# Adding the output bias of two attentions on GpSimd instead of VectorE

## The chip, the cores and the metric

The kernel runs on one core of one Trainium2 chip. The metric is the device time of one execution, in microseconds (us); the median of the runs is compared. The core's engines work side by side, each in the order of its own instruction stream, and wait for each other at semaphores: PE (TensorE; its weight loads are shown as PEld), DVE (VectorE), ACT (ScalarE), POOL (GpSimd) and SP (SyncE, which here only issues DMAs).

## The reference, cut to what matters

Four blocks follow each other on x of shape (8, 256, 256), in float32, each with its residual sum: a cross-attention, a stack of six layers, a second cross-attention of the same form with other weights, and a feed-forward block. The change touches the two cross-attentions (16 heads of 16 columns):

```python
x = x + attention(layernorm(x), ctx, ctx)
...
Q, K, V = query @ Wq + bq, key @ Wk + bk, value @ Wv + bv
scores = einsum(Q, K) / sqrt(16)
attn = softmax(scores)
out = einsum(attn, V)
return out @ Wo + bo
```

`bo` is the output bias: 256 numbers, added to every row of the attention's output. The stack that follows the first attention reads layernorm(x) of the sum.

## The kernel before, in words

`attend_phase` (from L1085) is written out once for the first attention (`first` is true, its tiles are called a_...) and once for the second (`first` is false, tiles c_...). The work is tiled by sample (8 of them, m = 0 to 7; 256 rows as two tiles of 128 partitions, so a sample of x is 128x512 in the resident array `y`) and within a sample by pairs of heads: 8 pairs a sample, 64 in all, numbered g.

The order of each engine is written out by hand. A step n has eight slots, and a table for each engine (`X_PE_SLOTS`, `X_DVE_SLOTS`, `X_ACT_SLOTS`) says what it does in each slot, with a lag: the entry ("turn probs", 0, 4) in slot j works at pair 8(n-1) + j - 4. Everything is unrolled. For a pair the chain is: scores (PE, L1292), maxima (DVE, L1431), exponentials (ACT, L1526), inverse of the sums (DVE, L1443), scaling of the probabilities by that inverse (POOL, L1619, two halves, one for each head), turning them (PE transposes, L1303, eight: four for each half), moving the turned ones out of PSUM (ACT L1534 for the first half, DVE L1450 for the second), weighing the values (PE, L1318, for two pairs together). Output parts follow (ACT L1540, DVE L1454), and when all of a sample are there, the output projection on PE ("wo", L1219 to L1221).

DVE takes the projection of sample m in slot 2 of step m+3, between the inverse of pair 8m+13 and that of pair 8m+14: L1418 adds the PSUM bank to `y` and signals `wo_read` (which also frees the bank for PE's transposes L1273), then L1421 adds the bias and signals `x_summed`. In the first attention DVE then takes the rows' statistics (L1354, L1359, `mv2_ready`), POOL makes the inverse deviation of them (L1608, L1610) and DVE normalises the rows (L1385, "norm out", late in slot 5) for the stack; SP stores the sum to DRAM once `x_summed` is there (L1662). In the second attention nothing inside the phase waits for `x_summed`.

POOL's own order has no table; it is this loop:

```python
for n in range(BATCH + 2):
    for j in range(XPAIRS):
        g = XPAIRS * (n - 1) + j - X_POOL_LAG
        if pair_on(g):
            normalise(g, g % 4)
        if j == 0 and on(n):
            inverse_deviation(n, 0, mv_ready, rs_part, rstd_ready)
        elif first and j == X_POOL_OUT[0] and on(n - X_POOL_OUT[1]):
            inverse_deviation(n - X_POOL_OUT[1], 1, mv2_ready, rs2_part, rstd2_ready)
        else:
            next(jobs, None)
```

`X_POOL_LAG` is 1 and `X_POOL_OUT` is (6, 2), so in step m+2 POOL scales pair 8m+12 in slot 5, pair 8m+13 in slot 6 and pair 8m+14 in slot 7, and the inverse deviation of sample m's output stands behind pair 8m+13. `jobs` splits weights for the phase that comes next, one piece to a free slot: a DMA issue (L1938) and, a slot later, a cast and a subtraction (L1941, L1943), for 22 units in the first attention; nine units in the second.

Of the kernel before, what the change touches and what calls it, by code (L numbers as in the profile page):

```python
# [10 lines left out]
ALU = mybir.AluOpType  # L11
# [3 lines left out]
P = 128  # L15
BATCH, SEQ, DIM = 8, 256, 256
TILES = SEQ // P
# [1005 lines left out]
X_POOL_OUT = (6, 2)  # L1023
# [61 lines left out]
def attend_phase(nc, ctx, y, ident, d_x, d_ctx, d_w, d_bias, d_ident, d_sum, first, pool_jobs, spare=None, prepared=None,  # L1085
# [9 lines left out]
    def sb(name, shape, dt=F32):  # L1095
        return ctx.enter_context(nc.sbuf_tensor(tag + name, shape, dt))

    def sem(name):
        return nc.alloc_semaphore(tag + name)

    if first:
        w_h, w_l = sb("w_h", [P, KD, XW], F32R), sb("w_l", [P, KD, XW], F32R)
        wo_h, wo_l = sb("wo_h", [P, XQ, DIM], F32R), sb("wo_l", [P, XQ, DIM], F32R)
        bias = sb("bias", [P, 4 * DIM])
        x_in_tile = None
        c_in_tile = sb("c_in_tile", [P, TILES, DIM])
    else:
        bias, x_in_tile, c_in_tile = prepared.bias, prepared.x_in_tile, prepared.c_in_tile
# [38 lines left out]
    def weight_unit(u):  # L1147
        if u < W_UNITS:
# [12 lines left out]
    rinv_ready, otl_ready, wo_read = sem("rinv_ready"), sem("otl_ready"), sem("wo_read")  # L1161
    x_summed, stats2_ready, mv2_ready, y_normed = (sem("x_summed"), sem("stats2_ready"), sem("mv2_ready"),
                                                   sem("y_normed"))
# [10 lines left out]
    ident_in, w_in, wo_in, bias_in = sem("ident_in"), sem("w_in"), sem("wo_in"), sem("bias_in")  # L1174
# [6 lines left out]
    def on(m):  # L1181
        return 0 <= m < BATCH

    def later(m, first_=0):
        return m > first_

    def pair_on(g):
        return 0 <= g < BATCH * XPAIRS
# [4 lines left out]
    def settle(eng):  # L1193

        eng.nop(nofuse=True)
# [6 lines left out]
    def mm_bank(use, idx):  # L1202
        return ps_mm[[u[:2] for u in ORDER].index((use, idx)) % 2]

    def y_of(m):
        return y[:, bass.ds(m * TILES * DIM, TILES * DIM)]
# [140 lines left out]
    def _(dve):  # L1347
        ve = nc.vector

        def stats(m, which, signal, out_signal):  # L1350
            if later(m):
                dve.wait_ge(y_normed if which else z_ready, m)
            for t in range(TILES):
                mm = ve.bn_stats(bst[:, which, t, :], y[:, bass.ds(m * TILES * DIM + t * DIM, DIM)])  # L1354
            mm.then_inc(signal, 1)
            dve.wait_ge(signal, m + 1)
            settle(dve)
            for t in range(TILES):
                mm = ve.bn_aggr(mv[:, which, t, :], bst[:, which, t, :])  # L1359
            mm.then_inc(out_signal, 1)  # L1360
# [27 lines left out]
        def evacuate(n, use, idx, lag):  # L1388
            m = n - lag
            if not on(m):  # L1390
                return
            bank_ = mm_bank(use, idx)
            if use in ("zt", "ct"):
                hi, lo, got, done = ((zTh, zTl, zth_ready, ztl_ready) if use == "zt" else
                                     (cTh, cTl, cth_ready, ctl_ready))
                dve.wait_ge(got, m + 1)
                ve.tensor_tensor(lo.rearrange("p k s -> p (k s)"), bank_[:],
                                 hi.bitcast(F32).rearrange("p k s -> p (k s)"), ALU.subtract).then_inc(done, 1)
            elif use == "qk":
                i = 2 * m + idx  # L1400
                dve.wait_ge(proj_done, i + 1)
                if later(i):
                    dve.wait_ge(parts_l, 2 * i)
                qkf = qk[:].rearrange("p w h d -> p w (h d)")
                ve.scalar_tensor_tensor(out=qkf[:, 0], in0=bank_[:, 0:DIM], scalar=XDH ** -0.5, in1=bias[:, 0:DIM],
                                        op0=ALU.mult, op1=ALU.add)
                ve.tensor_tensor(qkf[:, 1], bank_[:, DIM:2 * DIM], bias[:, DIM:2 * DIM], ALU.add).then_inc(qk_biased, 1)
            elif use == "v":
                dve.wait_ge(v_done, m + 1)
                if later(m):  # L1410
                    dve.wait_ge(pv_done, 4 * XQ * m)
                ve.tensor_tensor(v[:].rearrange("p t (a r) -> p t a r", r=XROWS)[:, :, :, 0:XDH],
                                 bank_[:].rearrange("p (t a d) -> p t a d", t=TILES, d=XDH),
                                 bias[:, 2 * DIM:3 * DIM].rearrange("p (a d) -> p a d", d=XDH).unsqueeze(1)
                                 .broadcast_to([P, TILES, XHEADS, XDH]), ALU.add).then_inc(v_ready, 1)
            elif use == "wo":
                dve.wait_ge(wo_done, m + 1)
                ve.tensor_tensor(y_of(m), bank_[:], y_of(m), ALU.add).then_inc(wo_read, 1)  # L1418
                dve.wait_ge(wo_read, m + 1)
                y3 = y_of(m).rearrange("p (t d) -> p t d", t=TILES)  # L1420
                ve.tensor_tensor(y3, y3, bias[:, 3 * DIM:4 * DIM].unsqueeze(1).broadcast_to([P, TILES, DIM]),  # L1421
                                 ALU.add).then_inc(x_summed, 1)
                if first:
                    dve.wait_ge(x_summed, m + 1)
                    settle(dve)
                    stats(m, 1, stats2_ready, mv2_ready)
# [29 lines left out]
        def step(n):  # L1456
            for j, slot in enumerate(X_DVE_SLOTS):
                for what, idx, lag in slot:
                    m = n - lag
                    if what in X_BANK_USES:  # L1460
                        evacuate(n, what, idx, lag)
                    elif what in X_PAIR_WORK:
                        g = XPAIRS * (n - 1) + j - lag
                        if not pair_on(g):
                            continue
                        if what == "move turned":
                            move_turned(g, (j - lag) % XPAIRS)
                        elif what == "invert":
                            invert_sums(g, (j - lag) % 4)
                        elif what == "maxima":  # L1470
                            maxima(g, (j - lag) % 4)
                    elif not on(m):
                        continue
                    elif what in ("rows in", "norm in") and not later(m):
                        continue
                    elif what == "rows in":
                        rows_in(m)
                    elif what == "norm in":
                        norm_in(m)
                    elif what == "norm out":  # L1480
                        if first:
                            norm_out(m)
                    elif what == "low parts":
                        low_parts(m, idx)
                    elif what == "low outputs":
                        low_outputs(m, idx)
# [113 lines left out]
    @block.gpsimd  # L1600
    def _(pool):
        gp = nc.gpsimd

        def inverse_deviation(m, which, got, part_signal, signal):
            pool.wait_ge(got, m + 1)
            if m:
                pool.wait_ge(y_normed if which else z_ready, m)
            gp.tensor_scalar(vareps[:, which, :], mv[:, which, :, 1], 1.0, EPS, ALU.mult, ALU.add).then_inc(part_signal, 1)  # L1608
            pool.wait_ge(part_signal, m + 1)
            gp.tensor_tensor(rstd[:, which, :], vareps[:, which, :], minus_half[:], ALU.pow).then_inc(signal, 1)  # L1610

        gp.memset(minus_half[:], -0.5).then_inc(minus_ready, 1)
        pool.wait_ge(minus_ready, 1)
        def normalise(g, r):

            pool.wait_ge(rinv_ready, g + 1)
            for h in range(2):
                part = probs[:, r % 2, h]
                gp.tensor_tensor(part, part, rinv[:, r, h, :].unsqueeze(2).broadcast_to([P, TILES, SEQ]),  # L1619
                                 ALU.mult).then_inc(normed, 1)  # L1620

        jobs = pool_jobs(pool)
        for n in range(BATCH + 2):
            for j in range(XPAIRS):
                g = XPAIRS * (n - 1) + j - X_POOL_LAG
                if pair_on(g):
                    normalise(g, g % 4)
                if j == 0 and on(n):
                    inverse_deviation(n, 0, mv_ready, rs_part, rstd_ready)
                elif first and j == X_POOL_OUT[0] and on(n - X_POOL_OUT[1]):  # L1630
                    inverse_deviation(n - X_POOL_OUT[1], 1, mv2_ready, rs2_part, rstd2_ready)
                else:
                    next(jobs, None)
        for _ in jobs:
            pass
# [464 lines left out]
```

## Time and profile before

| | us |
|---|---|
| runs before | 3371.17, 3370.40, 3366.61 |
| median | 3370.4 |
| the profiled execution, its own time | 3364.5 |
| its span, first to last instruction | 3362.8 |
| first attention, about | 0 to 300 |
| stack of six layers, about | 300 to 2962 |
| second attention, about | 2962 to 3242 |
| feed-forward block, about | 3242 to 3363 |

The profile is one execution. Times in its rows are us from the start of the span. A row of the timeline gives start, duration, engine, line, operation, destination and sources, shape and count; several instructions that follow each other on one line are merged into one row (x2, x8), and in brackets stands how long the engine sat idle before it and which instruction ended that. The mean granted TensorE clock was 0.983 of full speed.

### The profile page before, as it was taken

How to read it: one execution, taken by the hardware profiler on the slowest of the kernel's cores; microseconds unless marked ns; L12 is line 12 of the kernel's file. 1: busy time of each engine (PE TensorE's matmuls, PEld its weight loads, DVE VectorE, ACT ScalarE, POOL GpSimd, SP SyncE). 2: the span in 40 equal slices, each digit the busy share in tenths (PEclk: the TensorE clock that was granted, in tenths of full speed). 3: DMA queues.
4: the chain of work that ended last, by engine and by line, in shares of the span. 5: the costliest groups of instructions: out<-in, count | busy, mean ns of one | idle time of the engine just before them, and what ended most of it. 6: DMA issues, size and time to landing. Idle time of an engine off the chain costs nothing. (4 is left out here: it accounts for less than half of the span.)

```text
span 3362.8 us, 94088 instructions
## 1 busy us (share of the span) xinstructions
PE 3192.5 (95%) x29920; PEld 2730.7 (81%) x29920; DVE 2807.9 (84%) x8982; ACT 2510.4 (75%) x6927; POOL 2272.1 (68%) x2042
## 2 busy tenths in 40 slices
PE   7996899999999999999999999999999999879989
PEld 5774788888888888888888888888888888767769
DVE  6995788898888888888888888888888888669954
ACT  6884777777877777787778777777877787658952
POOL 6775665598656897657975579855799565456630
PEclk8998999999999999999999999999999999979999
DMA  2110000011000110000100001000011000010000
GB/s 70 55 37 28 9 5 9 14 32 45 10 9 4 36 41 20 6 7 30 41 26 5 8 23 42 29 9 8 16 42 35 8 4 5 28 42 23 14 4 23
DMA packets 36875, 75.81 MB, mean 23 GB/s; under 512 B 6096, under 2 KB 14112, under 8 KB 36736
## 3 DMA queue, kind: packets, MB, share of 16 engines
q0 software_dynamic: 12448, 41.96, 4.5%
q1 hardware_dynamic: 24288, 32.22, 2.9%
q8 instruction: 61, 1.00, 0.1%
q14 instruction: 78, 0.64, 0.1%
HBM read 54.25 MB, written 4.19 MB: 17 GB/s over the span
## 5 line engine op out<-in xcount | busy, mean ns | idle before, releaser
L678 ACT ACTIVATE probs<-probs,nbias,qsc 128x128 f32<-128x128 f32 x1536 | 740.5, 485 | 139.6 <-DVE nbias L464 138.8
L844 POOL TENSOR_TENSOR qk_tok<-qk_tok,rot_tmp 128x512 f32<-128x512 f32 x384 | 496.2, 1292 | 381.6 <-DVE rot_tmp L511 381.4
L837 POOL TENSOR_TENSOR probs<-probs,rinv 128x512 f32<-128x512 f32 x384 | 425.3, 1108 | 212.2 <-DVE rinv L448 212.2
L260 PE MATMUL ps_mm<-wh,xth 128*128 128x512 f32 x1152 | 484.5, 421 | 8.6 <-ACT v L707 3.4
L262 PE MATMUL ps_mm<-wh,xtl 128*128 128x512 f32 x1152 | 455.7, 396 | 0.0
L261 PE MATMUL ps_mm<-wl,xth 128*128 128x512 f32 x1152 | 455.0, 395 | 0.0
L458 DVE CUSTOM_DVE_ANT_0 probs<-ps_sim,mask 128x128 f32<-128x128 f32 x1536 | 351.5, 283 | 43.3 <-issue 22.4
L698 ACT ACTIVATE squares<-ps_mm 128x512 f32<-128x512 f32 x384 | 229.9, 599 | 127.5 <-PE ps_mm L262 110.6
L260 PE MATMUL ps_mm<-xnh,wh 128*124 128x256 f32 (+1 forms) x1056 | 305.8, 290 | 7.0 <-DVE xnl L559 3.3
L505 DVE TENSOR_TENSOR qk_tok<-ps_mm,rope 128x512 f32<-128x512 f32 x384 | 262.4, 683 | 52.0 <-ACT squares L698 44.2
L511 DVE TENSOR_TENSOR rot_tmp<-ps_mm,rope 128x256 f32<-128x256 f32 x768 | 286.3, 414 | 21.4 <-POOL qk_tok L844 21.4
L262 PE MATMUL ps_mm<-xnh,wl 128*124 128x256 f32 (+1 forms) x1056 | 298.1, 282 | 0.0
L261 PE MATMUL ps_mm<-xnl,wh 128*124 128x256 f32 (+1 forms) x1056 | 297.9, 282 | 0.0
L855 POOL TENSOR_TENSOR rn<-ssc,minus_half 128x16 f32<-128x16 f32 x96 | 280.9, 2926 | 15.4 <-POOL ssc L851 14.7
L678 ACT ACTIVATION_READ_ACCUMULATOR probs<-probs,nbias,qsc 128x1 f32 x1536 | 290.2, 189 | 0.0
L673 ACT COPY probsT<-ps_pt 128x512 f32<-128x512 f32 x384 | 227.5, 592 | 82.4 <-PE ps_pt L397 77.9
L858 POOL TENSOR_TENSOR rn<-ssc,minus_half 128x16 f32<-128x16 f32 x96 | 279.6, 2913 | 0.0
L517 DVE TENSOR_REDUCE ss<-squares 128x8 f32<-128x512 f32 x384 | 259.3, 675 | 0.0
L262 PEld LDWEIGHTS ps_mm<-wh,xtl 128*128 128x128 f32 x1152 | 217.2, 189 | 51.6
L412 PE MATMUL ps_sim<-qkT 64*64 64x128 f32 x6144 | 256.3, 282 | 0.0
L397 PE MATMUL ps_pt<-ident,probs 128*128 128x128 f32 x1536 | 239.0, 278 | 13.4 <-POOL probs L837 13.3
L260 PEld LDWEIGHTS ps_mm<-wh,xth 128*128 128x128 f32 x1152 | 217.9, 189 | 40.2 <-ACT v L707 4.1
(254 smaller groups left out, 10205.0 us busy)
## 6 DMA issues: line engine op xcount, KB each, us to landing
raw<-in_stack_w POOLq DMA_DIRECT2D x98, 256.0 KB, 3.0
ycur<-y SPq DMA_DIRECT2D x48, 256.0 KB, 2.3
raw<-in_stack_w POOLq DMA_DIRECT2D x20, 248.0 KB, 3.0
a_raw<-in_stack_w POOLq DMA_DIRECT2D x16, 256.0 KB, 3.0
shifted<-y SPq DMA_DIRECT2D x48, 56.0 KB, 1.9
c_raw_int<-in_ffn_w POOLq DMA_DIRECT2D x9, 256.0 KB, 3.0
y<-in_x SPq DMA_DIRECT2D x8, 256.0 KB, 2.8
a_c_in_tile<-in_ctx SPq DMA_DIRECT2D x8, 256.0 KB, 3.1
```

Source lines behind the costliest of these rows:

```text
L260: pe.matmul(out, lhs_h, rhs_h, start=start, stop=False, **kw)
L261: pe.matmul(out, lhs_h, rhs_l, start=False, stop=False, **kw)
L262: return pe.matmul(out, lhs_l, rhs_h, start=False, stop=stop, **kw)
L458: mm = ve.tensor_tensor_reduce(out=probs[:, r % 2, c, :], in0=ps_sim[h][:, t * P:(t + 1) * P], in1=mask[:, t, :], scale=1.0, scalar=-1.0e3 ...
L505: ve.tensor_tensor(qk_tok[:, which, t, :].rearrange("p (e d) -> p e d", d=DH), bank_[:].rearrange("p (e d) -> p e d", d=DH), rope[:, which ...
L511: mm = ve.tensor_tensor(tmp4[:, :, s, :], ps4[:, :, 1 - s, :], rope[:, which, 1, t, 32 * s:32 * s + 32].unsqueeze(1).broadcast_to([P, 8, 32]),
L517: ve.tensor_reduce(ss[:, which, :].rearrange("p (a b c) -> p a b c", a=4, b=2)[:, :, t, :], squares[:].rearrange("p (a c d) -> p a c d", a ...
L678: mm = sc.activation(probs[:, r % 2, c, :], probs[:, r % 2, c, :], ACT.Exp, bias=nbias[:, r, c:c + 1], scale=qsc[:, p, c:c + 1], accum_out ...
L837: gp.tensor_tensor(probs[:, r % 2], probs[:, r % 2], rinv[:, r, :].unsqueeze(2).broadcast_to([P, BLOCKS, P]), ALU.mult).then_inc(normed, 1)
L844: gp.tensor_tensor(qk_tok[:, which, t, :], qk_tok[:, which, t, :], rot_tmp[:], ALU.add).then_inc(qk_rotated, 1)
L855: gp.tensor_tensor(rn[:, 1, :], ssc[:, 1, :], minus_half[:, 0:16], ALU.pow).then_inc(rnk_ready, 1)
L858: gp.tensor_tensor(rn[:, 0, :], ssc[:, 0, :], minus_half[:, 0:16], ALU.pow).then_inc(rn_ready, 1)
```

## The change

The addition of the bias (L1421) leaves DVE's order and goes into POOL's, as `add_bias(m)` in slot 5 of step m+2, behind the scaling of pair 8m+12 and ahead of that of pair 8m+13. It waits for `wo_read` of sample m. The slot no longer takes a piece of `jobs` in steps 2 to 9. In the first attention DVE still waits for `x_summed` before its statistics.

```diff
             elif use == "wo":
                 dve.wait_ge(wo_done, m + 1)
                 ve.tensor_tensor(y_of(m), bank_[:], y_of(m), ALU.add).then_inc(wo_read, 1)
-                dve.wait_ge(wo_read, m + 1)
-                y3 = y_of(m).rearrange("p (t d) -> p t d", t=TILES)
-                ve.tensor_tensor(y3, y3, bias[:, 3 * DIM:4 * DIM].unsqueeze(1).broadcast_to([P, TILES, DIM]),
-                                 ALU.add).then_inc(x_summed, 1)
                 if first:
                     dve.wait_ge(x_summed, m + 1)
                     settle(dve)
...
+        def add_bias(m):
+            if first and not later(m):
+                pool.wait_ge(bias_in, 16)
+            pool.wait_ge(wo_read, m + 1)
+            y3 = y_of(m).rearrange("p (t d) -> p t d", t=TILES)
+            gp.tensor_tensor(y3, y3, bias[:, 3 * DIM:4 * DIM].unsqueeze(1).broadcast_to([P, TILES, DIM]),
+                             ALU.add).then_inc(x_summed, 1)
+
...
                 if j == 0 and on(n):
                     inverse_deviation(n, 0, mv_ready, rs_part, rstd_ready)
+                elif j == X_POOL_OUT[0] - 1 and on(n - X_POOL_OUT[1]):
+                    add_bias(n - X_POOL_OUT[1])
                 elif first and j == X_POOL_OUT[0] and on(n - X_POOL_OUT[1]):
```

## Rows read from the trace of the kernel before

**Rows 1.** The page, part 1: busy time, share of the span and instructions of each engine.

```profile
PE 3192.5 (95%) x29920; PEld 2730.7 (81%) x29920; DVE 2807.9 (84%) x8982; ACT 2510.4 (75%) x6927; POOL 2272.1 (68%) x2042
```

**Rows 2.** Busy time by stretch: stretch, length, engines, clock, DMA share, GB/s.

```profile
87.00:296.00 209.00, 186.28 (x1624) 145.43 (x1618) 182.40 (x370) 168.66 (x556) 146.59 (x163) 0.98 0.13 38
...
3045.00:3240.00 195.00, 182.46 (x1628) 141.58 (x1625) 166.35 (x333) 168.79 (x557) 112.29 (x111) 1.00 0.05 12
```

**Rows 3.** Instructions of L1418 and L1421: count, ns min/median/max, first and last start.

```profile
L1418 DVE TENSOR_TENSOR y<-a_ps_mm,y x8: 673/681/691, 86.8 to 295.6; 128x512 f32<-128x512 f32 x8
...
L1421 DVE TENSOR_TENSOR y<-y,a_bias x8: 691/692/693, 87.5 to 296.3; 128x512 f32<-128x512 f32 x8
L1421 DVE TENSOR_TENSOR y<-y,qk_tok x8: 691/692/693, 3045.9 to 3240.7; 128x512 f32<-128x512 f32 x8
```

**Rows 4.** Timeline of POOL, first attention, around the output of sample m = 1.

```profile
115.61 2.04 POOL L1619 TENSOR_TENSOR a_probs<-a_probs,a_rinv 128x512 f32<-128x512 f32 x2 [0.27 <-DVE a_rinv L1443]
117.59 0.58 POOL L1938 DMA_DIRECT2D a_raw<-in_stack_w  x1
118.98 2.03 POOL L1619 TENSOR_TENSOR a_probs<-a_probs,a_rinv 128x512 f32<-128x512 f32 x2 [0.80 <-DVE a_rinv L1443]
123.14 0.19 POOL L1608 TENSOR_SCALAR a_vareps<-a_mv 128x2 f32<-128x2 f32 x1 [2.13 <-DVE a_mv L1359]
123.41 0.71 POOL L1610 TENSOR_TENSOR a_rstd<-a_vareps,a_minus_half 128x2 f32<-128x2 f32 x1
124.11 2.03 POOL L1619 TENSOR_TENSOR a_probs<-a_probs,a_rinv 128x512 f32<-128x512 f32 x2
126.10 0.60 POOL L1941 CAST wh<-a_raw 128x512 fp32r<-128x512 f32 x1
126.78 1.31 POOL L1943 TENSOR_TENSOR wl<-a_raw,wh 128x512 fp32r<-128x512 f32 x1
```

**Rows 5.** Timeline of DVE, same stretch.

```profile
120.43 0.68 DVE L1418 TENSOR_TENSOR y<-a_ps_mm,y 128x512 f32<-128x512 f32 x1
121.14 0.69 DVE L1421 TENSOR_TENSOR y<-y,a_bias 128x512 f32<-128x512 f32 x1
121.94 0.75 DVE L1354 BATCH_NORM_STATS2 a_bst<-y 128x6 f32<-128x256 f32 x2
122.80 0.25 DVE L1359 BATCH_NORM_AGGREGATE a_mv<-a_bst 128x2 f32<-128x6 f32 x2
```

**Rows 6.** Timeline of PE, same stretch: turning of pairs 8m+13, 8m+14 and 8m+16.

```profile
123.04 1.36 PE L1303 MATMUL a_ps_pt<-ident,a_probs 128*128 128x128 f32 x8
...
125.82 1.09 PE L1303 MATMUL a_ps_pt<-ident,a_probs 128*128 128x128 f32 x8
...
133.32 0.86 PEld L1303 LDWEIGHTS a_ps_pt<-ident,a_probs 128*128 128x128 f32 x8 [0.41 <-POOL a_probs L1619]
```

**Rows 7.** The page, part 5: a 128x512 addition of two SBUF tiles on POOL, in the stack.

```profile
L844 POOL TENSOR_TENSOR qk_tok<-qk_tok,rot_tmp 128x512 f32<-128x512 f32 x384 | 496.2, 1292 | 381.6 <-DVE rot_tmp L511 381.4
```

**Rows 8.** Timeline of the second attention around the output of sample m = 2.

```profile
3104.51 2.04 POOL L1619 TENSOR_TENSOR c_probs<-c_probs,c_rinv 128x512 f32<-128x512 f32 x2 [1.32 <-DVE c_rinv L1443]
...
3105.97 0.68 DVE L1418 TENSOR_TENSOR y<-c_ps_mm,y 128x512 f32<-128x512 f32 x1
...
3108.17 2.04 POOL L1619 TENSOR_TENSOR c_probs<-c_probs,c_rinv 128x512 f32<-128x512 f32 x2 [1.62 <-DVE c_rinv L1443]
...
3108.59 1.06 PE L1303 MATMUL c_ps_pt<-ident,c_probs 128*128 128x128 f32 x8
...
3111.31 1.09 PE L1303 MATMUL c_ps_pt<-ident,c_probs 128*128 128x128 f32 x8
```

**Rows 9.** Timeline of the first attention: input rows of the next sample, and PE behind them.

```profile
133.12 2.80 DVE L1376 TENSOR_SCALAR a_z<-y,a_mv,a_rstd 128x256 f32<-128x256 f32 x2
...
138.44 0.42 PEld L1245 LDWEIGHTS a_ps_mm<-ident,a_z 128*128 128x128 f32 x4 [2.41 <-DVE a_v L1412]
```

**Rows 10.** Timeline: end of the first attention, and one unhindered pair of L1376.

```profile
6.05 0.75 DVE L1376 TENSOR_SCALAR a_z<-y,a_mv,a_rstd 128x256 f32<-128x256 f32 x2 [1.20 <-POOL a_rstd L1610]
...
298.26 0.19 POOL L1608 TENSOR_SCALAR a_vareps<-a_mv 128x2 f32<-128x2 f32 x1 [10.04 <-DVE a_mv L1359]
```

## The prediction

> **What bounds the kernel now.** I read the busy times first. PE is busy for 95% of the span, DVE for 84%, POOL for 68% [rows 1]; but the change lies in the two attentions alone, some 580 of 3363 us, so the stretches count. Over the part with outputs, 87 to 296 us, PE is busy for 186.3 of 209.0 us, DVE for 182.4, ACT for 168.7, POOL for 146.6; in the second attention for 182.5 of 195.0, 166.4, 168.8 and 112.3 [rows 2]. No engine is full and all are close: each waits in turn for the others, and what counts is which wait ends last at a given place. So I went to the timeline around one output, sample m = 1. The reader is to see four things. DVE adds the projection at 120.43 and the bias at 121.14 [rows 5]. POOL scales pair 8m+12 from 115.61, pair 8m+13 already from 118.98, before DVE has the projection, and then sits idle for 2.13 us until the statistics are there at 123.05 [rows 4, 5]. PE turns pair 8m+13 from 123.04, two us after its scaling ended, but turns pair 8m+14 from 125.82 while POOL scales it until 126.14, and later waits 0.41 us for POOL outright [rows 4, 6]. And the add on DVE is 0.69 us, sixteen times, eight in each attention [rows 3].
>
> **What is removed.** Sixteen adds of 0.69 us on DVE with 0.03 us between them and the one before: 0.72 each [rows 3, 5], at most 11.5 us if DVE were the path everywhere.
>
> **What is added.** Sixteen adds on POOL. The nearest row is an addition of two SBUF tiles of the same shape there: 1.29 us, over 384 instructions [rows 7]. Bounds: 1.02 us, half of a merged scaling [rows 4], as if the repeated bias row cost like the scaling's repeated factor; and 1.31 us, the subtraction of weights [rows 4], with 0.3 us more where POOL is hindered. I take 1.29, since operation, shape and two full operands are the same. The Trainium skill, "GPSIMD Engine Reference", section "Performance versus the Vector engine", speaks against the move: it gives a two-input add as 1.96 times slower on GpSimd and keeps elementwise work on VectorE. By that ratio the add would be an estimated 1.36 us and the sum below about 1 us larger.
>
> **What is moved is the order, and that is the cost.** The add stands ahead of the scaling of pair 8m+13, but what it waits for ends behind the moment at which that scaling could start. First attention, m = 1: the projection is in `y` at 120.43 + 0.68 = 121.11; a signal from DVE takes 0.09 us to start POOL (statistics end 123.05, POOL starts 123.14) [rows 4, 5]. The add runs 121.20 to 122.49, pair 8m+13 122.49 to 124.52 instead of 118.98 to 121.01: 3.5 us later. Three things are queued behind it.
> - PE, which came for this pair at 123.04, finds the first half ready only at 123.5 and the second at 124.5; it had begun the second about 0.7 us into its 1.36 us [rows 6], at 123.7. That is 0.8 to 0.9 us of PE.
> - DVE waits for the bias before its statistics: these start at about 122.6 instead of 121.94, 0.7 us later. They end before POOL is free, so this delay is hidden behind POOL's own.
> - POOL makes the inverse deviation behind pair 8m+13, 0.97 us (123.14 to 124.11) [rows 4], from 124.6, and pair 8m+14 from 125.5 instead of 124.11: 1.4 us later. PE came for it at 125.82 and began its second half some 0.55 us on, at 126.4; that half is now scaled at 127.55. PE's delay grows to 1.2 at the least and, with the signal, to 1.35.
>
> Nothing gives it back that I can see: DVE, ACT and PE go on in the same order, each waiting for another that has moved by the same amount, up to the wait of 2.41 us that PE spends on DVE's values [rows 9]: that is a wait on DVE, whose own work (maxima, moves) follows PE. I take 1.35 for samples 0 to 6. The pieces of `jobs` shift too: the one in slot 5 was a DMA issue of 0.58 us in cover of a wait of 0.80; without it slot 7 has a DMA issue in place of the 1.99 us of cast and subtraction (126.10 to 128.09) in every other step [rows 4], and the 0.41 us wait for pair 8m+16 [rows 6] can absorb that much: 0.4 back in three samples, 1.2 in all. All 22 units still end inside the phase, one step later. Sum: 7 x 1.35 - 1.2 = 8.2. Sample 7 has no pair left; the end is a plain chain of projection, bias, statistics, inverse deviation (POOL idle 10.04 before it) [rows 10], so the add costs 1.29 + 0.09 - 0.72 = 0.66. First attention: 8.9 us.
>
> SP's store, and the load queued behind it, start 0.7 later; the rows that wait for the store are normalised only behind those of 133.12, over ten us on [rows 5, 9]: nothing.
>
> Second attention, m = 2: the projection is there at 3106.65, the add runs 3106.74 to 3108.03, pair 8m+13 to 3110.07 instead of 3104.51 to 3106.55. PE came at 3108.59 and began the second half at about 3109.1 [rows 8]: 0.95, with the signal 1.05 us. Pair 8m+14 follows at once, to 3112.1, and PE, 1.05 late, wants its second half at 3112.9 (3111.31 + 0.55 + 1.05): in time. DVE's 0.72 us are free, but its next maxima wait for PE, so nothing is won. 7 x 1.05 + 0.6 at the end = 8.0 us.
>
> Sum: 16.9, say 17 us. Against the profiled execution that is 3364.5 + 17 = 3381.5; the median lies 5.9 above that execution, so 3387.4.
>
> **Rivals.** *Cover*: PE is idle for 22.7 and 12.5 us in the two stretches [rows 2], more than the sum, and if these idle pieces gave the delay back each time, only the two ends would remain, 1.3 us: 3371.7. Against it: the idle pieces are short and end with work that the delay pushes too.
>
> *The lock*: the pair of L1376 takes 2.80 us where the same pair alone takes 0.75 [rows 9, 10], beside POOL's work, and PE's 2.41 us wait comes out of it. The Trainium skill, "SBUF — State Buffer", section "Who interferes with whom", says why: such a VectorE operation and a GpSimd one lock each other out for a whole instruction. The rows agree with that. The shifted pieces of `jobs` now fall elsewhere around this pair. At best 2.05 us of it are saved, in about half the samples, at worst another scaling (2.03) is waited for in six: +12, 3399.6; the forecast lets the pair be as long as it was.
>
> *DVE decides* (faster): if PE did not need pair 8m+13 before 3110.07, that is if it came 1.0 us later for the second half, the second attention would win 0.72 x 8 = 5.8 us and the first nothing: 3364.6. For it: DVE is as busy as PE in the first stretch. Against it: PE's row starts at 3108.59, in steady rhythm.
>
> That the add doesn't run on POOL, or not where the diff says, I see no way for.
>
> **How the numbers follow.** Forecast 0.72; cover 0.11; lock 0.12; DVE decides 0.05. About 0.2%, 6.7 us, is what a measurement can tell from no change. Forecast and lock are slower by more than that, save 0.01 for a forecast that is mostly given back: slower 0.83, same 0.12, faster 0.05. Range: with the add between 1.02 and 1.6 us the 15 pieces move the sum by -4 to +5; half of the delay given back leaves 8.5 us, 3379, less the 4.6 us by which runs differ: 3375. Above, the lock's 3399. That leaves out the cover and the faster case, 0.16.
>
> **What would show it.** L1421's 16 rows gone; 16 POOL adds of about 1.3 us, each behind an idle of about 3.5 us (117.65 to 121.20 here) ended by DVE L1418; the scaling behind each without idle; PE's L1303 waiting for POOL L1619 once or twice per sample, in both attentions; DVE idle 1.4 us before L1354 in the first, released by POOL; the stack and the feed-forward block unchanged in length; each period longer by about 1.3 and 1.05 us. It is wrong if PE turns pair 8m+13 without a wait, or if the length of L1376's pair moves by a us or more.

## The result, and the profile after

The changed kernel's median is 3386.1 us over 6 runs (3379.7 to 3391.6), against 3367.4 us over 6 runs before (3360.2 to 3371.2): a ratio of 1.0054 [1.0042, 1.0065], about 18 us slower. Forecast were 3387.4 us and 17 us; the 3387.4 stood on a median of three runs before, 3370.4. The execution that was profiled has a span of 3386.3 us at a mean clock of 0.979; the one of before had 3362.8 at 0.983. The six runs of the changed kernel follow their clock: 3379.7 and 3380.9 us at 0.982, 3391.6 at 0.977. That is worth keeping in mind below.

The page of the changed kernel, busy time, against [rows 1]:

```profile
PE 3198.1 (94%) x29920; PEld 2732.4 (81%) x29920; DVE 2798.8 (83%) x8966; ACT 2515.2 (74%) x6927; POOL 2289.4 (68%) x2058
```

Sixteen instructions left DVE and sixteen came to POOL. PE's busy time rose by 5.6 us although it has the same 29920 instructions: the first sign that the clock has a part in this.

Instructions of the new line, against [rows 3] (count, ns min/median/max, first and last start):

```profile
L1623 POOL TENSOR_TENSOR y<-y,a_bias x8: 1262/1276/1282, 87.6 to 315.4; 128x512 f32<-128x512 f32 x8
L1623 POOL TENSOR_TENSOR y<-y,qk_tok x8: 1262/1277/1284, 3062.4 to 3262.6; 128x512 f32<-128x512 f32 x8
```

The waits of the changed kernel (us in total, times, longest):

```profile
POOL y L1623 <- DVE y L1418: 71.2, 16, 13.6
...
DVE a_bst L1354 <- POOL y L1623: 11.7, 8, 1.5
```

The add takes 1.28 us, and POOL stands 71.2 us idle in front of it, waiting for the projection. Without the longest of 13.6 us, at the end of the first attention, that is 57.6 us in 15 waits. DVE in turn waits 1.46 us a sample for the bias.

The timeline around sample m = 1 of the first attention, against [rows 4 to 6] and [rows 9]. The scaling is now L1615, the inverse deviation L1604 and L1606:

```profile
122.66 0.68 DVE L1418 TENSOR_TENSOR y<-a_ps_mm,y 128x512 f32<-128x512 f32 x1
123.42 1.28 POOL L1623 TENSOR_TENSOR y<-y,a_bias 128x512 f32<-128x512 f32 x1 [3.53 <-DVE y L1418]
...
124.66 2.04 POOL L1615 TENSOR_TENSOR a_probs<-a_probs,a_rinv 128x512 f32<-128x512 f32 x2
124.80 0.75 DVE L1354 BATCH_NORM_STATS2 a_bst<-y 128x6 f32<-128x256 f32 x2 [1.46 <-POOL y L1623]
...
125.76 0.66 PE L1303 MATMUL a_ps_pt<-ident,a_probs 128*128 128x128 f32 x4 [0.51 <-POOL a_probs L1615]
...
126.75 0.66 PE L1303 MATMUL a_ps_pt<-ident,a_probs 128*128 128x128 f32 x4 [0.34 <-POOL a_probs L1615]
126.79 0.19 POOL L1604 TENSOR_SCALAR a_vareps<-a_mv 128x2 f32<-128x2 f32 x1
...
127.77 2.03 POOL L1615 TENSOR_TENSOR a_probs<-a_probs,a_rinv 128x512 f32<-128x512 f32 x2
...
129.85 0.66 PE L1303 MATMUL a_ps_pt<-ident,a_probs 128*128 128x128 f32 x4 [0.34 <-POOL a_probs L1615]
...
136.64 2.95 DVE L1376 TENSOR_SCALAR a_z<-y,a_mv,a_rstd 128x256 f32<-128x256 f32 x2
...
142.12 0.42 PEld L1245 LDWEIGHTS a_ps_mm<-ident,a_z 128*128 128x128 f32 x4 [2.83 <-DVE a_v L1412]
```

Read it from the projection (122.66): the add follows it, pair 8m+13 follows the add, the inverse deviation and pair 8m+14 follow in line, with no idle time between them. PE, which went ahead without a wait before [rows 6], now waits for both halves of pair 8m+13 (0.51 and 0.34) and for the last half of 8m+14. That half is turned 7.85 us after the start of L1418 (130.51 - 122.66), against 6.48 before (126.91 - 120.43, [rows 5, 6]): 1.37 us later.

The second attention, sample m = 2, against [rows 8]:

```profile
3123.86 0.68 DVE L1418 TENSOR_TENSOR y<-c_ps_mm,y 128x512 f32<-128x512 f32 x1
3124.62 1.28 POOL L1623 TENSOR_TENSOR y<-y,qk_tok 128x512 f32<-128x512 f32 x1 [3.54 <-DVE y L1418]
...
3125.85 4.04 POOL L1615 TENSOR_TENSOR c_probs<-c_probs,c_rinv 128x512 f32<-128x512 f32 x4
...
3126.95 0.66 PE L1303 MATMUL c_ps_pt<-ident,c_probs 128*128 128x128 f32 x4 [0.50 <-POOL c_probs L1615]
...
3127.95 0.66 PE L1303 MATMUL c_ps_pt<-ident,c_probs 128*128 128x128 f32 x4 [0.34 <-POOL c_probs L1615]
```

The same picture: pair 8m+13 is turned 4.75 us after the start of L1418, before 3.68: 1.07 us later.

**By stage** (first attention up to the first transfer of the stack, stack, second attention, feed-forward), the two profiled executions have 304.4 / 2660.3 / 277.8 / 120.3 us before and 324.1 / 2657.6 / 284.0 / 120.6 after. So the two attentions take 19.7 and 6.2 us more, the stack 2.7 less, the rest the same.

**A length and PE's busy time in it.** For the first attention the most useful view is the windows: the stretch from the first start of L1418 to the sixth (five samples, always the same 1302 matmuls). Columns: stretch, length, busy time of PE, PEld, DVE, ACT, POOL, granted clock, DMA share, GB/s. Before:

```profile
86.80:252.00 165.20, 150.76 (x1302) 119.17 (x1300) 152.56 (x307) 138.31 (x451) 124.00 (x139) 0.97 0.15 45
252.00:280.08 28.08, 25.40 (x226) 19.35 (x224) 21.41 (x47) 23.76 (x84) 17.86 (x19) 1.00 0.03 11
280.08:295.55 15.47, 10.32 (x102) 7.05 (x100) 8.19 (x20) 6.80 (x23) 4.93 (x6) 1.00 0.05 18
```

After:

```profile
86.81:263.67 176.86, 155.75 (x1302) 122.64 (x1300) 150.10 (x302) 139.49 (x451) 127.39 (x142) 0.93 0.14 44
263.67:292.78 29.11, 25.41 (x226) 19.11 (x224) 20.64 (x46) 24.06 (x84) 19.57 (x21) 1.00 0.03 11
292.78:314.67 21.89, 16.17 (x102) 10.94 (x100) 7.59 (x19) 6.80 (x23) 8.18 (x9) 0.61 0.04 13
```

The stretch of five samples is 11.7 us longer. PE's idle time in it went from 14.44 to 21.11 us: 6.67 us, 1.33 a sample. The other 4.99 us are PE's busy time, for the same matmuls at a mean clock of 0.93 in place of 0.97. In the last step the split is starker: 5.85 of 6.42 us are busy time, at 0.61. So there are two effects, waits and clock, and the idle time separates them. All experiments on the first attention are read in this way.

| first attention, five samples | length | PE busy | PE idle | last step (6 to 7) |
|---|---|---|---|---|
| before | 165.20 | 150.76 | 14.44 | 15.47 |
| e2, this part as before | 165.15 | 150.77 | 14.38 | 19.32 |
| e8, this part as before | 163.69 | 149.22 | 14.47 | 15.48 |
| after | 176.86 | 155.75 | 21.11 | 21.89 |
| e3, only here as the change | 173.02 | 151.88 | 21.14 | 21.95 |
| e4, with the piece of `jobs` | 174.48 | 153.31 | 21.17 | 22.35 |
| e5, end on DVE | 173.00 | 151.94 | 21.06 | 15.47 |
| e1, add behind the pair | 167.07 | 149.16 | 17.91 | 16.13 |
| e6, wait alone | 169.44 | 152.37 | 17.07 | 21.63 |
| e10, wait, no bias | 167.60 | 153.05 | 14.55 | 15.65 |
| e7, no bias | 158.20 | 146.05 | 12.15 | 14.83 |
| e9, bias early | 160.96 | 148.96 | 12.00 | 14.83 |

Kernels with the same order have the same idle time to 0.11 us (the three with the code of before, and again the four from the changed kernel to e5), while their busy time differs by up to 3.9 us from one execution to the next: the clock is what scatters.

### The profile page after: what moved, and what is told of

Its sections match the earlier page's. It is cut to its first block and busy times, and to the rows that moved or that the text cites. A ratio compares the mean times of both kernels' runs of the same rounds, so it can differ in the third digit from the quotient of the medians.

```text
span 3386.3 us, 94089 instructions
## 1 busy us (share of the span) xinstructions
PE 3198.1 (94%) x29920; PEld 2732.4 (81%) x29920; DVE 2798.8 (83%) x8966; ACT 2515.2 (74%) x6927; POOL 2289.4 (68%) x2058
```

## The experiments

My theory was that of the prediction: what costs is the place, ahead of pair 8m+13, not the work on POOL. The first four kernels were made to tell place from work, the two attentions from each other, and the pieces of `jobs` from both.

**e1: the add behind pair 8m+13.** POOL's loop against that of the kernel before; slot 5 takes its piece of `jobs` again.

```diff
-                elif first and j == X_POOL_OUT[0] and on(n - X_POOL_OUT[1]):
-                    inverse_deviation(n - X_POOL_OUT[1], 1, mv2_ready, rs2_part, rstd2_ready)
+                elif j == X_POOL_OUT[0] and on(n - X_POOL_OUT[1]):
+                    add_bias(n - X_POOL_OUT[1])
+                    if first:
+                        inverse_deviation(n - X_POOL_OUT[1], 1, mv2_ready, rs2_part, rstd2_ready)
```

> The add stays on GpSimd in both attentions, but stands behind the scaling of pair 8m+13 instead of ahead of it, and slot 5 keeps its piece of weight splitting. Theory (the order costs, not the add): pair 8m+13 is scaled on time again; in the first attention the add runs while GpSimd was idle, and the inverse deviation and pair 8m+14 come 0.6 us later, so at most 0.4 us per sample and 0.7 at the end, about 3 us; in the second attention the add ends before pair 8m+14 can start, so 0 per sample and 0.6 at the end. Ratio to the kernel before 1.000 to 1.002. Rival (an add on GpSimd costs wherever it stands, by its 1.28 us or by locking VectorE out): 15 to 18 us, ratio about 1.005. Second rival (VectorE's freed 0.72 us count once the order is right): 4 to 6 us faster, ratio 0.9985.

Measured: 3370.8 us, 1.0007 [0.9997, 1.0017]: no difference from before, with all sixteen adds on POOL. The timeline of e1 in the first attention:

```profile
155.96 2.03 POOL L1615 TENSOR_TENSOR a_probs<-a_probs,a_rinv 128x512 f32<-128x512 f32 x2 [0.80 <-DVE a_rinv L1439]
...
158.17 1.27 POOL L1623 TENSOR_TENSOR y<-y,a_bias 128x512 f32<-128x512 f32 x1 [0.18 <-DVE y L1418]
```

The scaling is back at its old place, in time for PE, and the add waits 0.18 us instead of 3.5. So the slower addition as such, 1.28 against 0.69 us, cannot be what costs 18 us. It is not quite free in the first attention: PE's idle time there is 3.5 us above that of before (0.7 a sample, where I had expected 0.4 at most): the statistics come 1.46 us after the projection instead of 0.83 [rows 5], and the inverse deviation and pair 8m+14 stand behind them. That is half of the 6.7 us that the change adds. In the second attention the step from sample to sample is 30.4 us, as before.

**e2 and e3: one attention each.** The other one keeps its add on DVE. The edit of e2, on top of the change (e3 has `if not first` and `elif first and`):

```diff
                 if first:
+                    dve.wait_ge(wo_read, m + 1)
+                    y3 = y_of(m).rearrange("p (t d) -> p t d", t=TILES)
+                    ve.tensor_tensor(y3, y3, bias[:, 3 * DIM:4 * DIM].unsqueeze(1).broadcast_to([P, TILES, DIM]),
+                                     ALU.add).then_inc(x_summed, 1)
+                if first:
                     dve.wait_ge(x_summed, m + 1)
...
-                elif j == X_POOL_OUT[0] - 1 and on(n - X_POOL_OUT[1]):
+                elif not first and j == X_POOL_OUT[0] - 1 and on(n - X_POOL_OUT[1]):
```

> Only the second attention has its add on GpSimd, ahead of pair 8m+13 as in the change; the first attention is as before. Theory: each period of the second attention is 0.72 us longer, as in the trace of the change, the step to the last sample 1.0 and the end 0.6 longer: 6 us, ratio 1.0018, and the first attention's clock and periods as before. Rival (the two shares are equal, the trace of the change shows an accident): 9 us, ratio 1.0027.

> Only the first attention has its add on GpSimd, ahead of pair 8m+13. Theory: the first attention's own share, 12 us by what is left of the median difference when the second's 6 us are taken off, and up to 20 by the one trace: ratio 1.0036 to 1.006. If the long end of the first attention (TensorE at half clock from sample 6 to 7, 6.4 us) belongs to the change and not to that one execution, the profile shows it again. Rival (the recorded trace was unlucky there): ratio 1.0027, no half clock at the end.

Measured: e2 3373.9 us, 1.0017 [1.0007, 1.0027], about 5.8 us; e3 3378.5 us, 1.0032 [1.0022, 1.0043], about 10.8 us. Together 16.6 of the 18.2. In e2's second attention the step is 31.1 us, as in the changed kernel, against 30.4 before: 0.72 us a sample, not 1.05. In e3 PE's idle time of the first attention is the changed kernel's (21.14 us), and the long last step is there again, as expected (21.95 us); its ratio lies below the 1.0036 that I had expected at the least, between that and the rival's 1.0027.

**e4: the piece of `jobs` stays in slot 5, ahead of the add.**

```diff
                 elif j == X_POOL_OUT[0] - 1 and on(n - X_POOL_OUT[1]):
+                    next(jobs, None)
                     add_bias(n - X_POOL_OUT[1])
```

> The change as it is, but slot 5 still takes a piece of weight splitting (always a DMA issue) ahead of the add, so that the pieces stand in the slots they had before. Theory of the prediction (losing the piece in slot 5 gave 0.4 us back in three samples): 1 us slower than the change, ratio 1.0057. Rival (the shifted pieces are what made the steps from sample 3 to 4 and 4 to 5 longer by 4.1 and 3.2 us): 4 to 5 us faster than the change, ratio 1.004, with these steps 1.4 longer than before and no more.

Measured: 3387.9 us, 1.005 [1.0035, 1.0066]: not to be told from the change, and between the theory's 1.0057 and the rival's 1.004. PE's idle time is 21.17 us against 21.11. That the shifted pieces give back 1.2 us, as I had in the sum, is not to be seen; nor that they cost anything.

**e5: samples 6 and 7 of the first attention add on DVE as before, all else as the change.** The last step had gained 6.4 us at a clock of 0.61.

```diff
+                if first and m >= BATCH - 2:
+                    dve.wait_ge(wo_read, m + 1)
+                    y3 = y_of(m).rearrange("p (t d) -> p t d", t=TILES)
+                    ve.tensor_tensor(y3, y3, bias[:, 3 * DIM:4 * DIM].unsqueeze(1).broadcast_to([P, TILES, DIM]),
+                                     ALU.add).then_inc(x_summed, 1)
...
-                elif j == X_POOL_OUT[0] - 1 and on(n - X_POOL_OUT[1]):
+                elif j == X_POOL_OUT[0] - 1 and on(n - X_POOL_OUT[1]) and not (first and n - X_POOL_OUT[1] >= BATCH - 2):
```

> The change, but in the first attention the bias of samples 6 and 7 is added by VectorE as before. Theory (at the end of the first attention the wait of 1.5 us for pair 61 leaves TensorE idle, and its clock is then granted at half for the rest of the phase): the step from sample 6 to 7 is 15.5 to 19.3 us again, as with the code of before, instead of 21.9, and the granted clock there is 0.7 to 1.0; 4 to 6 us less than the change, ratio 1.0037 to 1.0042. Rival (the clock at the end falls because of what came earlier in the phase, and not by this wait): the step stays at 21 to 22 us, ratio 1.005.

Measured: 3382.3 us, 1.0048 [1.0035, 1.0061]. The ratio lies nearer to the rival's 1.005 than to the theory's 1.0037 to 1.0042, and doesn't part this kernel from the change. The step from sample 6 to 7 does: 15.47 us, as in the theory. Windows of the changed kernel at the end of the first attention (columns as above):

```profile
290.00:295.00 5.00, 3.67 (x39) 2.41 (x37) 2.48 (x6) 3.30 (x13) 1.46 (x2) 1.00 0.00 0
295.00:300.00 5.00, 2.83 (x13) 1.91 (x13) 3.95 (x11) 2.77 (x10) 4.83 (x7) 0.68 0.15 56
300.00:305.00 5.00, 4.07 (x27) 2.43 (x27) 1.12 (x2) 0.89 (x3) 1.88 (x2) 0.50 0.00 0
305.00:310.00 5.00, 3.08 (x22) 1.46 (x21) 1.76 (x4) 0.93 (x2) 0.00 (x0) 0.50 0.00 0
```

The same of e5, whose sample 6 is at 291.5 us:

```profile
290.00:295.00 5.00, 3.28 (x34) 2.18 (x35) 4.76 (x12) 3.32 (x12) 1.77 (x4) 1.00 0.14 52
295.00:300.00 5.00, 2.96 (x30) 1.69 (x30) 2.77 (x7) 3.17 (x11) 4.22 (x5) 1.00 0.02 3
300.00:305.00 5.00, 3.08 (x33) 2.30 (x32) 2.17 (x5) 0.96 (x2) 0.00 (x0) 1.00 0.00 0
```

What PE did ahead of the fall, in the changed kernel:

```profile
295.86 0.66 PE L1303 MATMUL a_ps_pt<-ident,a_probs 128*128 128x128 f32 x4 [1.53 <-POOL a_probs L1615]
```

With the late scaling PE waits 1.53 us for pair 8m+13; the granted clock falls in the slice from 295 us (0.68), is 0.50, the 1.2 GHz level, in the slices behind it, and the step takes 21.89 us. With the add on DVE it stays at 1.00 and the step takes 15.47. But the fall doesn't belong to the change alone. In the three traces with this code of before PE waits 1.05 and 0.77 us there; the clock held in two of them (before 15.47 us, e8 15.48) and fell in one (e2 19.32, at 0.73). With the wait of 1.53 us it fell in all three traces (the change, e3, e4), in e6 after one of 1.41, and in e10 it held after one of 1.24. So the late pair makes the fall more frequent; it is not its only cause.

**e6: the wait alone.** The kernel before, DVE adds as it did; POOL only waits for the projection ahead of pair 8m+13.

```diff
                 else:
                     next(jobs, None)
+                if j == X_POOL_OUT[0] - 1 and on(n - X_POOL_OUT[1]):
+                    pool.wait_ge(wo_read, n - X_POOL_OUT[1] + 1)
```

> The kernel before, with one wait put into GpSimd's order: behind the scaling of pair 8m+12 it waits for wo_read of sample m. VectorE adds the bias as before. Theory (it is the wait and the 1.28 us of the add together that make pair 8m+13 late for TensorE): with the wait alone that pair is scaled 121.2 to 123.2 in the trace of before, its first half ready before TensorE comes at 123.04 and its second before 123.7; the inverse deviation is 0.1 to 0.2 us later. Nothing to 1 us in all, ratio 1.000 to 1.0004. Rival (standing behind the projection is itself the cost): half of the change or more, ratio 1.0025 and above.

Measured: 3375.4 us, 1.0026 [1.0015, 1.0036], about 8.8 us, the rival's figure: a miss for the first attention, where I had expected next to nothing. The second attention keeps its 30.4 us a step, as expected: without the add behind it the wait costs nothing there. The timeline of e6 in the first attention:

```profile
156.86 0.69 DVE L1421 TENSOR_TENSOR y<-y,a_bias 128x512 f32<-128x512 f32 x1
156.91 2.53 POOL L1619 TENSOR_TENSOR a_probs<-a_probs,a_rinv 128x512 f32<-128x512 f32 x2 [3.01 <-DVE y L1418]
```

The scaling now runs beside DVE's bias add and takes 2.53 us instead of 2.03. The Trainium skill, "SBUF — State Buffer", section "Who interferes with whom", has the rule: a VectorE operation with two SBUF inputs gets in the way of a GpSimd instruction that reads SBUF. The row agrees, with 0.5 us for an add of 0.69. PE's idle time is 17.07 us, 2.6 more than before; the rest is clock, in the last step above all (21.63 us).

**e7 and e10: the bias left out.** To price the freed DVE and the wait apart, both kernels leave out the addition of the bias in both attentions; those who waited for `x_summed` wait for `wo_read`. e10 has the wait of e6 on top.

```diff
-                dve.wait_ge(wo_read, m + 1)
-                y3 = y_of(m).rearrange("p (t d) -> p t d", t=TILES)
-                ve.tensor_tensor(y3, y3, bias[:, 3 * DIM:4 * DIM].unsqueeze(1).broadcast_to([P, TILES, DIM]),
-                                 ALU.add).then_inc(x_summed, 1)
                 if first:
-                    dve.wait_ge(x_summed, m + 1)
+                    dve.wait_ge(wo_read, m + 1)
...
-                sp.wait_ge(x_summed, n - 1)
+                sp.wait_ge(wo_read, n - 1)
```

> The output bias of both attentions is left out: nobody adds it, and what waited for the sum waits for the projection. This is the most that any place for the add can win. Theory (neither attention is held by VectorE at this place): nothing per sample in the second attention, 0.4 us per sample at most in the first, 0.72 at each end, together 2 to 4 us, ratio 0.9988 to 0.9995. Rival (VectorE decides): 16 times 0.72, 11.5 us, ratio 0.9966.

> The output bias of both attentions is left out, as in the run without it, and GpSimd waits for wo_read of sample m behind the scaling of pair 8m+12. Theory (in the run with the wait alone, pair 8m+13 took 2.53 us in place of 2.03 because it ran beside L1421 on VectorE, which reads two SBUF tiles; that, and not the wait, made the first attention slower): without L1421 pair 8m+13 takes 2.03 to 2.1 us, the inverse deviation is at most 1.0 us later than without the wait, the first attention's periods are 31.5 to 32.5, ratio 0.997 to 0.9985. Rival (the wait itself costs): the first attention's periods 33 us and more, ratio 0.9995 or above.

Measured: e7 3357.0 us, 0.9971 [0.9961, 0.9982], 9.7 us faster; e10 3367.5 us, 1.0000 [0.9991, 1.0009]. Both fell outside what my theory gave, e7 towards the rival's figure, e10 on the rival's side. e7's gain is in the first attention; in the second the step stays 30.4 us, so there DVE's eight adds were worth nothing until the last sample. The two kernels differ by the wait alone, so without any add the wait costs 10.5 us. The timeline of e7:

```profile
153.93 0.68 DVE L1418 TENSOR_TENSOR y<-a_ps_mm,y 128x512 f32<-128x512 f32 x1
154.71 0.75 DVE L1354 BATCH_NORM_STATS2 a_bst<-y 128x6 f32<-128x256 f32 x2
...
155.90 0.19 POOL L1604 TENSOR_SCALAR a_vareps<-a_mv 128x2 f32<-128x2 f32 x1 [1.28 <-DVE a_mv L1359]
...
166.56 1.43 DVE L1376 TENSOR_SCALAR a_z<-y,a_mv,a_rstd 128x256 f32<-128x256 f32 x2
166.74 2.15 POOL L1615 TENSOR_TENSOR a_probs<-a_probs,a_rinv 128x512 f32<-128x512 f32 x2 [0.28 <-DVE a_rinv L1439]
...
171.23 0.42 PEld L1245 LDWEIGHTS a_ps_mm<-ident,a_z 128*128 128x128 f32 x4 [1.76 <-DVE a_v L1412]
```

The timeline of e10:

```profile
136.46 2.94 DVE L1376 TENSOR_SCALAR a_z<-y,a_mv,a_rstd 128x256 f32<-128x256 f32 x2
...
158.67 2.03 POOL L1615 TENSOR_TENSOR a_probs<-a_probs,a_rinv 128x512 f32<-128x512 f32 x2 [3.03 <-DVE y L1418]
...
160.79 0.19 POOL L1604 TENSOR_SCALAR a_vareps<-a_mv 128x2 f32<-128x2 f32 x1
```

In e7 the inverse deviation begins 1.29 us after the projection's end (155.90 against 154.61); before it was 2.03 [rows 4, 5], in e10 2.21, in the changed kernel 3.45. POOL is then early enough to have time over ahead of the scaling beside L1376 (0.28 idle), and L1376's pair takes 1.43 us instead of 2.80 and PE's wait 1.76 instead of 2.41 [rows 9]. In e10 the same pair takes 2.93 to 2.94 in four samples and PE waits 2.59 to 2.72 behind them. PE's idle time is 12.15 us in e7, 14.55 in e10; the busy times, 146.05 at a clock of 1.00 and 153.05 at 0.96, make the larger part of the difference: 2.4 us of waits came with 7.0 us of clock.

**e8: in the second attention the add is done twice**, the first time into a tile that nobody reads; the first attention is as before. On top of e2:

```diff
...
+            both = bias[:, 3 * DIM:4 * DIM].unsqueeze(1).broadcast_to([P, TILES, DIM])
+            if m:
+                pool.wait_ge(spent, m)
+            gp.tensor_tensor(aside[:].rearrange("p (t d) -> p t d", t=TILES), y3, both, ALU.add).then_inc(spent, 1)
             gp.tensor_tensor(y3, y3, both, ALU.add).then_inc(x_summed, 1)
```

> As the run with only the second attention's add on GpSimd, but GpSimd does it twice, the first time into a tile that nobody reads. Theory (each us by which pair 8m+13 is late beyond what TensorE can give back is a us of the period): periods of the second attention 30.39 + 0.72 + 1.28 = 32.4 us, its end 1.28 later, about 10 us more than with the single add, some 3384 us. Rival (TensorE and VectorE have more to give back): periods of 31.5 us or less, under 3379 us.

A single execution: 3386.2 us. Its second attention takes 301.1 us, 17.1 above e2's. The timeline of e8:

```profile
3109.71 1.28 POOL L1633 TENSOR_TENSOR c_aside<-y,qk_tok 128x512 f32<-128x512 f32 x1 [3.54 <-DVE y L1420]
...
3110.95 1.26 POOL L1634 TENSOR_TENSOR y<-y,qk_tok 128x512 f32<-128x512 f32 x1
...
3113.27 0.66 PE L1305 MATMUL c_ps_pt<-ident,c_probs 128*128 128x128 f32 x4 [1.72 <-POOL c_probs L1622]
```

Its windows, from one projection to the next:

```profile
3042.71:3075.03 32.32, 29.10 (x262) 22.77 (x260) 27.36 (x56) 27.88 (x91) 20.66 (x20) 1.00 0.06 17
3075.03:3108.95 33.92, 30.69 (x262) 24.11 (x260) 27.37 (x56) 28.20 (x91) 20.65 (x20) 0.95 0.06 17
```

The doubled add has its price at a clock of 1.00: 32.32 us against 31.11, 1.21 us for 1.26 of work. Once PE has to wait, each us of POOL is one of the path. Most of the rest of the 17.1 us is clock again: with PE's wait at 1.72 us instead of 0.50 the clock falls in three of the five full steps, to 0.95 on average, and such a step takes 33.5 to 33.9 us; the last one takes 18.75, at 0.82, instead of 15.83.

**e9: the bias is added by POOL early.** If POOL has room, but not behind the projection, the bias can go into `y` ahead of it: in slot 3 of step m+1, once the rows of sample m are normalised for the attention. DVE adds the projection and goes straight to the statistics.

```diff
                 dve.wait_ge(wo_done, m + 1)
+                dve.wait_ge(y_biased, m + 1)
                 ve.tensor_tensor(y_of(m), bank_[:], y_of(m), ALU.add).then_inc(wo_read, 1)
...
+        def add_bias(m):
...
+            pool.wait_ge(z_ready, m + 1)
+            y3 = y_of(m).rearrange("p (t d) -> p t d", t=TILES)
+            gp.tensor_tensor(y3, y3, bias[:, 3 * DIM:4 * DIM].unsqueeze(1).broadcast_to([P, TILES, DIM]),
+                             ALU.add).then_inc(y_biased, 1)
...
+                if j == 3 and on(n - 1):
+                    add_bias(n - 1)
```

> GpSimd adds the bias to x in y long before the projection: behind the scaling of pair 8m+2 and the piece of weight splitting in slot 3 of step m+1, once the input rows of sample m are normalised. VectorE adds the projection to that and goes straight to the statistics; nobody waits for the add. All that the reference asks is computed. Theory (the move costs by its place in the order alone, and in the first attention the 0.72 us of VectorE are worth 2 us a sample when the chain to the pair of L1376 becomes shorter): the add falls into an idle piece of 1.6 us of GpSimd, the first attention's periods are 31.5 to 32 us as without the bias, the second attention's 30.4, ratio 0.9965 to 0.998, faster than both kernels. Rival (1.28 us more on GpSimd cost something in any order): ratio 1.000 or above.

Measured: 3360.1 us, 0.9975 [0.9964, 0.9986]: 8.4 us faster than the kernel before, 26 faster than the change. The timeline of e9:

```profile
168.78 1.43 DVE L1377 TENSOR_SCALAR a_z<-y,a_mv,a_rstd 128x256 f32<-128x256 f32 x2
...
173.44 0.42 PEld L1246 LDWEIGHTS a_ps_mm<-ident,a_z 128*128 128x128 f32 x4 [1.75 <-DVE a_v L1413]
...
176.74 1.30 POOL L1625 TENSOR_TENSOR y<-y,a_bias 128x512 f32<-128x512 f32 x1
```

The add runs on POOL without idle time ahead of it, and the five samples have e7's idle time (12.00 against 12.15 us) with the bias in it. It is not free everywhere: from the second attention's first statistics to its first projection e9's trace takes 83.1 us, the eleven others 79.9 to 80.6, and PE waits there 1.9 us for POOL's scalings instead of 0.5.

## Why the prediction was right, and where it was not

**The order step held.** POOL idles 3.5 us ahead of the add, pair 8m+13 follows it at once, PE waits 0.85 us for its two halves (forecast 0.8 to 0.9) and is 1.37 us behind after pair 8m+14 (forecast 1.35). PE's idle time grew by 1.33 us a sample over five samples, against 1.35. e1 and e9 show that the place makes this, not the work: with the same adds one pair later no difference from before is left that the runs can tell, though half of PE's added idle time in the first attention stays, and in e9, where the add waits for nothing late, that idle time is no higher than without an add.

**The size of the add held**: 1.28 us against 1.29 from [rows 7]. Against DVE's 0.69 this is a ratio of 1.84; by the 1.96 of the Trainium skill, "GPSIMD Engine Reference", section "Performance versus the Vector engine", it would have been an estimated 1.36, and the row was nearer.

**First attention, 8.9 us forecast.** By waits alone it is 8.9 measured as well: 6.67 over five samples, 1.03 in the sixth step, 0.57 (6.42 - 5.85) in the seventh and 0.6 behind the last projection (324.1 - 314.67 against 304.4 - 295.55). Two terms in it were wrong and cancelled: the 1.2 us given back by the shifted pieces are not there (e4), and the last two of the seven samples cost less than 1.35. That the total agrees is luck to this extent.

**The term that was missing is TensorE's clock.** The prediction priced each wait at its own length. In the profiled execution the five samples and the last step spend 4.99 + 5.85 = 10.8 us more of PE's busy time on the same matmuls, and each period of the five grew by 2.3 us on average where 1.3 were forecast. Both executions are single ones, and the clock scatters; by the medians e3's first attention costs 10.8 us in all, so some 2 of them are clock typically (10.8 - 8.9; an estimate, with an interval of 3.5 us on either side). The clocks of all runs give another estimate: they average 0.982 for the kernel before and 0.980 for the changed kernel and for e3, and the kernel before has a median of 3372.1 us in its runs at 0.980 and of 3363.0 in those at 0.984, 2.3 us for 0.001, so the difference would be worth some 4 us. How large the term is on average stays an estimate. The rows could have warned: the mean clock of 0.98 in the stretch of [rows 2] stands beside PE waits of 2.41 us [rows 9].

**Second attention, 8.0 us forecast, 6.2 in the trace and 5.8 by e2.** The 1.05 us were measured as 1.07 at pair 8m+13. "Nothing gives it back" failed here: only 0.72 a sample is left at the next projection, so 0.35 is regained behind it; by what, no run parts. Seven steps give 5.4 between the first and the last projection (194.8 to 200.2 us).

So the sum of 17 came out near 18 with one term too large by about 2 us and one of 2 to 4 us, by these estimates, absent: the step is right, the closeness of the total in part luck.

**The rivals.** *Cover* is out: PE's idle time grew by what was added. *The lock* as priced (+12 us) is out: L1376's pair takes 2.40, 2.95, 2.40, 2.94 and 2.34 us over the samples, before 2.80 three times, 2.74 and 1.43. Only the last changed by close to a us (0.91), short of what the prediction had called a sign of being wrong. *DVE decides* was looked for in the wrong attention. In the second, a freed DVE is worth nothing (e1, e7). In the first, where I gave it nothing, it is worth 7.0 us over five samples (e7 against before, 165.20 to 158.20), through the chain projection, statistics, inverse deviation, POOL's later scalings, L1376's pair, PE's wait and clock. The change frees DVE of the add but makes that chain longer, 3.45 us in place of 2.03, and so pays where it could have won. e9 takes the win. Over the kernels PE's idle time in the five samples follows the length of this chain, from the projection's end to the inverse deviation: 1.29 and 1.30 us with 12.15 and 12.00 of idle time (e7, e9), 2.03 with 14.44 (before), 2.21 with 14.55 (e10), 2.65 with 17.91 (e1), 2.71 with 17.07 (e6), 3.45 with 21.11 (the change). Only e1 and e6 stand the other way round; this is an order seen over these kernels, and no run changed the length of the chain alone.

**What stays open.** Why the clock fell after some of PE's waits for L1412 and not after others. In the profiled executions it fell after all five waits of 2.40 to 2.85 us in the changed kernel, after three of four of 2.1 to 2.4 before, after two of five of 1.5 to 1.8 in e9 and after none of five as long in e7. And in e6, how much of PE's 2.6 us of added idle time comes from the hindered scaling (0.5 us a sample) and how much from the order. e10 against e7 differs by the wait alone and has 2.4 us more; e6 against e10 differs by DVE's add, which hinders the scaling, and has 2.5 more. Each alone is as large as the whole, so the two do not add up and are not parted.

## What to carry to other kernels

An instruction that waits for a late producer holds up everything behind it in its engine's order: before moving work to a less busy engine, compare the moment its input is there with the moment the next instruction of that engine could start, and put it behind what could start earlier, or, for a sum, add the operand that is known early first. Look at the engine's idle time and its busy time on the same instructions apart; here a wait of TensorE of about two us was often followed by a fall of the clock that cost another 1.5 us, and 5.85 us at the end of a stage, so a shorter chain ahead of a recurring wait was worth more than the wait (e7, e9).

## What the runs showed of the hardware

- The price of one fall of the clock, from e9, where steps with nearly the same waits (2.3 to 2.6 us of PE's idle time) differ in little else: 31.53 and 31.75 us at 1.00, 33.23 and 33.19 at 0.95, so about 1.5 us each. The first two of these steps, columns as above:

```profile
91.39:122.92 31.53, 29.20 (x262) 23.01 (x260) 29.28 (x61) 27.54 (x91) 27.49 (x31) 1.00 0.17 52
122.92:156.15 33.23, 30.63 (x262) 24.51 (x260) 29.68 (x62) 27.65 (x91) 27.52 (x31) 0.95 0.16 49
```

- The levels of that clock. The Trainium skill, "TensorE: Matmul & The Clock Gate", section "Part 1: The HAM clock gate", names two levels, 1.2 and 2.4 GHz; the windows agree, with stretches at 0.50 and at 1.00.
- A POOL scaling of 2.03 us took 2.53 beside a DVE add of two SBUF tiles (e6), and 2.03 where that add is left out (e10).
- The same pair of L1376 (in e9 L1377, in e8 L1378) beside POOL's scaling has two lengths. Between the first and the sixth projection of both attentions the twelve traces have 120 such pairs: 77 take 1.43 to 1.44 us, and in all of them POOL stands idle for 0.28 to 0.90 us ahead of the scaling beside it; 43 take 2.33 to 2.95, and in all of them POOL comes to it straight from other work. No run was made to part this from other causes.
